# Scores ordered by halves of the queries, pair products spread over four groups, keys' rows kept in SBUF, and six unused products in the set-up of a one-core attention and expert kernel

## The diff under test

- Items run over the first half of the queries for all key tiles and heads of the group, then over the second half; before, the half changed every four items.
- The pair products 4 to 7 leave quads 11 to 14 of group 0 for group 1 (quad 0), group 2 (quad 1) and group 3 (quads 12 and 13), with their copies on VectorE.
- The copies `kn`, `kr`, `k1` and `k2` of the set-up go from VectorE to ScalarE. The keys' rows `kr` stay in SBUF, and their store to DRAM and the waits for it go.
- `again` puts six products of 128x512 f32, whose results nobody reads, among the set-up's instructions on TensorE.

```diff
+    PAIRS = {(1, 0): 4, (2, 1): 5, (3, 12): 6, (3, 13): 7}
...
     def place_of(item):
-        return item // GITEMS, item % GITEMS // 8, item % 8 // 4, item % 4
+        return item // GITEMS, item % (GITEMS // 2) // 4, item % GITEMS // (GITEMS // 2), item % 4
...
-            sp.wait_ge(kr_copied, 1)
-            sp.dma_start(g.kr_rows, kr[XR0:XC0, :]).then_inc(kr_saved, 16)
...
                 grp, kt, c, slot = place_of(item)
-                if item % GITEMS in (0, 4):
+                if item % (GITEMS // 2) == 0:
                     pe.wait_ge(qf_ready, 2 * grp + 1 + c)
...
                 pe.wait_ge(consts_ready, 1)
-                pe.wait_ge(pair_copied, KT)
+            if initial and grp in (0, 1):
+                pe.wait_ge(pair_copied, 5 + grp)
...
+            if initial and grp == 2:
+                pe.wait_ge(pair_copied, KT)
             pick = chosen[:].rearrange("p t e -> p (t e)")
...
-            if k == KT // 2:
+            if k == 4:
                 pe.wait_ge(u_read, 4)
+            if k == 5:
+                pe.wait_ge(xT_copied, 4)
+            if k == 6:
+                pe.wait_ge(u_read, 10)
...
+        def again(n, bank):
+            for _ in range(n):
+                pe.matmul(PS[:, bank, :], kmov[:, 0, 0:4].rearrange("p h r -> p (h r)"),
+                          kmov[:, 1].rearrange("p h r -> p (h r)"), start=True, stop=True)
...
-                if at in (11, 12, 13, 14):
-                    pair_product(at - 7)
+            if initial and (grp, at) in PAIRS:
+                pair_product(PAIRS[grp, at])
...
             weights_and_keys()
+            again(3, UB)
             turn_tokens(0, 0, 0)
             turn_tokens(0, 1, 1)
+            again(1, UB)
             turn_keys(0, 2)
             pe.wait_ge(kq_in, 16 * NA)
             pe.wait_ge(kr_copied, 1)
             own_scores(0, 4)
+            again(1, UB)
         query_product(0, 0)
+        if initial:
+            again(1, 3)
         query_product(0, 1)
...
             exponents(0)
+            act.wait_ge(pe_step, 4)
+            act.copy(kn[XR0:XC0], PS[XR0:XC0, 4, :].rearrange("p (h r) -> p r h", h=H)[:, 0:NA]).then_inc(kr_ready, 1)
+            act.copy(g.kr, PS[XR0:XC0, 4, :]).then_inc(kr_copied, 1)
+            act.wait_ge(pe_step, 5)
+            act.copy(k1[:], PS[0:PART, 6, :]).then_inc(k_halved, 1)
+            act.wait_ge(kres_ready, 1)
+            act.copy(k2[:], kres[:]).then_inc(k_halved, 1)
...
-            dve.wait_ge(pe_step, 4)
-            dve.tensor_copy(kn[XR0:XC0], PS[XR0:XC0, 4, :].rearrange("p (h r) -> p r h", h=H)[:, 0:NA]).then_inc(kr_ready, 1)
             tokens_shifted(0)
-            dve.tensor_copy(kr[XR0:XC0, :], PS[XR0:XC0, 4, :]).then_inc(kr_copied, 1)
             tokens_varied(0)
             tokens_normal(0)
+            dve.wait_ge(k_halved, 1)
+            dve.scalar_tensor_tensor(kres[:], k1[:], g.part_c[0:PART, 0:1], PS[0:PART, 6, :], ALU.mult, ALU.add).then_inc(kres_ready, 1)
             tokens_split(0)
-            dve.wait_ge(pe_step, 5)
-            k_rows = PS[0:PART, 6, :]
-            link(dve.tensor_copy(k1[:], k_rows))
-            link(dve.scalar_tensor_tensor(kres[:], k1[:], g.part_c[0:PART, 0:1], k_rows, ALU.mult, ALU.add))
-            link(dve.tensor_copy(k2[:], kres[:]))
+            dve.wait_ge(kres_ready, 1)
+            dve.wait_ge(k_halved, 2)
             dve.scalar_tensor_tensor(g.krb[0:PART, 0, :], k2[:], g.part_c[0:PART, 1:2], kres[:], ALU.mult, ALU.add)
...
+            if initial and grp in (1, 2):
+                pair_after(3 + grp)
             if grp == (1 if initial else 0):
...
-            if initial and grp == 0:
-                pairs_last()
+            if initial and grp == 3:
+                pair_after(6)
+                pair_after(7)
             if grp >= 2:
                 weigh(grp - 2)
...
+        few = held("few", [P, H * PART // 2 + DE])
+        g.kr = few[XR0:XC0, 0:H * PART]
-        g.woT_s, g.bt_ext, g.bcT = held("woT_s", [P, 2, DE]), held("bt_ext", [NB, DE]), held("bcT", [P, 2, NB])
+        g.woT_s, g.bt_ext, g.bcT = held("woT_s", [P, 2, DE]), few[0:NB, H * PART // 2:], held("bcT", [P, 2, NB])
```

More of the change, by code:

```diff
@@ L135, in attention @@
     mod_i, mod_sel, tri_f = early("mod_i", [P, P], I32), early("mod_sel", [P, P]), early("tri_f", [P, P])
-    kn, kr = early("kn", [XC0, NA, H]), early("kr", [XC0, H * PART])
+    kn = early("kn", [XC0, NA, H])
     xtok = late("xtok", [P, KT, QROWS])
@@ L147, in attention @@
     const_ready, gathered = sem("const_ready"), [sem(f"gathered{b}") for b in range(NBATCH)]
-    kr_ready, kq_in, kr_copied, kr_saved = sem("kr_ready"), sem("kq_in"), sem("kr_copied"), sem("kr_saved")
+    kr_ready, kq_in, kr_copied, k_halved = sem("kr_ready"), sem("kq_in"), sem("kr_copied"), sem("k_halved")
+    kres_ready = sem("kres_ready")
     dve_out, pe_step, va_zeroed, xq_set = sem("w_dve_out"), sem("w_pe_step"), sem("va_zeroed"), sem("xq_set")
@@ L317, in sync @@
             sp.wait_ge(heads_in, 16 * (NBATCH - 1))
-            sp.wait_ge(kr_saved, 16)
         for k in range(2):
@@ L692, in gpsimd @@
             pool.wait_ge(qf_ready, 1)
-            pool.wait_ge(kr_saved, 16)
         for grp in range(GROUPS):
@@ L1165, in pairs_first, with pair_after @@
                 pair_blocks(k + 2)
[L1167 to L1171, removed]
+        def pair_after(k):
+            pair_out(k)
+            if k + 2 < KT:
+                pair_blocks(k + 2)
         if initial:
@@ L1273, in row_maxima @@
     u_s, rmax = tmp("u_s", [P, HG, 4, P]), tmp("rmax", [P, NT, H])
-    kr = tmp("rm_kr", [XC0, H * PART])
-    kr_back = sem("rm_kr_back")
     zeroed, replicated, u_mm, u_copied = sem("rm_zeroed"), sem("rm_replicated"), sem("rm_u_mm"), sem("rm_u_copied")
@@ L1283, in sync @@
             sp.dma_start(xTr[32 * k:32 * k + NA, :], g.xT[XR0:XC0, 0:T]).then_inc(replicated, 16)
-        sp.dma_start(kr[XR0:XC0, :], g.kr_rows).then_inc(kr_back, 16)
         sp.wait_ge(replicated, 64)
-        sp.wait_ge(kr_back, 16)
     def vector(dve):
@@ L1332, in tensor @@
         pe.wait_ge(replicated, 64)
-        pe.wait_ge(kr_back, 16)
         with pe.Fori(0, NBATCH) as b:
@@ L1339, in tensor @@
                 for k in range(HG):
-                    last = pe.matmul(PS[:, 0, P * k:P * k + P], kr[XR0:XC0, P * k:P * k + P], xtile[XR0:XC0, 0, :],
+                    last = pe.matmul(PS[:, 0, P * k:P * k + P], g.kr[:, P * k:P * k + P], xtile[XR0:XC0, 0, :],
                                      start=True, stop=True)
@@ L1591, in tower @@
         g.xrows = nc.dram_tensor("xrows", (T, XW), I32, kind="Internal").ap()
-        g.kr_rows = nc.dram_tensor("kr_rows", (NA, H * PART), F32, kind="Internal").ap()
         g.slots = nc.dram_tensor("slots", (TROWS * P, 1), I32, kind="Internal").ap()
@@ L1613, in tower @@
         g.xT = held("xT", [QROWS, T])
-        g.woT_s, g.bt_ext, g.bcT = held("woT_s", [P, 2, DE]), held("bt_ext", [NB, DE]), held("bcT", [P, 2, NB])
+        few = held("few", [P, H * PART // 2 + DE])
+        g.kr = few[XR0:XC0, 0:H * PART]
+        g.woT_s, g.bt_ext, g.bcT = held("woT_s", [P, 2, DE]), few[0:NB, H * PART // 2:], held("bcT", [P, 2, NB])
         g.rt_s, g.bo_col, g.bo_s = held("rt_s", [P, 2, E]), held("bo_col_s", [P, 2]), held("bo_s", [1, D])
         g.m_rep, g.j_mask = held("m_rep", [P, H, NA]), held("j_mask", [P, 2, NJ])
-        g.krb, g.pat, g.xq = held("krb", [P, 2, H * PART], BF16), held("pat", [H, H * PART], BF16), held("xq", [P, T], BF16)
+        g.krb, g.pat, g.xq = held("krb", [P, 2, H * PART], BF16), few[0:H, 0:H * PART // 2].bitcast(BF16), held("xq", [P, T], BF16)
         g.ak = held("ak", [P, T], BF16)
```

## What the kernel has to compute

```python
def reference(x, coeff, bases, lbias, Wv, bv, Wo, bo, router, w13, w2):   # x: ids, 4 x 1024
    # token embedding: four bases mixed by a softmax of the token's coefficients
    h = einsum('bsn,nd->bsd', softmax(coeff[x]), bases + lbias) * sqrt(256) + lbias[2] * 0.1
    # attention with q = k = v, 16 heads of 16
    p = (layernorm(h) @ Wv.T + bv).reshape(b, s, 16, 16).transpose(0, 2, 1, 3)
    attn = softmax(einsum('bhqd,bhkd->bhqk', p, p) / 4)
    h = h + (einsum('bhqk,bhkd->bhqd', attn, p) -> b, s, 256) @ Wo.T + bo
    # experts: 8, the best 2 for each token, 256 -> 2 x 512 -> 256
    y = layernorm(h)
    best, idx = top_k(y @ router, 2);  w = softmax(best)
    gate, up = split(ragged_dot(y sorted by expert, w13));  hidden = silu(gate) * up
    return h + scatter_add(ragged_dot(hidden, w2) * w)
```

## Where the time went without the edit

| | |
|---|---|
| time, median of 3 runs | 868.72 us (867.3 to 871.92) |
| the profiled execution | 866.93 us, span 865.1 us |
| mean granted clock of TensorE | 0.948 |
| TensorE (PE) busy | 768.3 us, 89% of the span |
| ScalarE (ACT) busy | 545.0 us, 63% |
| VectorE (DVE) busy | 502.8 us, 58% |
| GpSimd (POOL) busy | 355.6 us, 41% |
| set-up, up to the first exponents | 0 to 33.1 us |
| attention | 33 to about 545 us, experts behind it |

### One profiled run, no edit

How to read it: one execution, slowest core, us unless ns; L and a number is a source line. 1 busy time by engine, 2 the same in 40 slices (tenths; PEclk the granted TensorE clock), 3 DMA queues, 4 the chain that set the end, 5 groups by cost and what they waited for, 6 DMA issues and landing times.

```text
span 865.1 us, 16575 instructions
## 1 busy us (share of the span) xinstructions
PE 768.3 (89%) x5249; PEld 300.2 (35%) x5250; DVE 502.8 (58%) x1575; ACT 545.0 (63%) x515; POOL 355.6 (41%) x305
## 2 busy tenths in 40 slices
PE   3699998989998999999999998289999999999992
PEld 2233222222222222222222222135555555555551
DVE  7634557546667557765755478854555555555540
ACT  0458997989997999989999997212222222222220
POOL 6760000330353232142123217256666666666652
PEclk9589998999999999999999999589999999999997
DMA  2030101242104101210110124359999999999973
GB/s 41 2 95 2 38 3 47 23 40 63 49 13 38 49 13 37 75 34 17 49 50 26 26 74 99 88 107 167 158 164 160 159 161 158 165 157 156 167 118 41
DMA packets 141363, 67.72 MB, mean 78 GB/s; under 512 B 114823, under 2 KB 136985, under 8 KB 141295
## 3 DMA queue, kind: packets, MB, share of 16 engines
q1 hardware_dynamic: 125262, 49.33, 29.2%
q0 software_dynamic: 16032, 17.55, 14.1%
HBM read 22.52 MB, written 17.57 MB: 46 GB/s over the span
## 4 chain that ended last, share of the span: by engine, by line
PE 72%; DVE 16%; ACT 5%; issue 5%; POOL 1%; DMA 0%; SPq 0%; ACTq 0%; DVEq 0%; POOLq 0%
PE PS L360 21%; PE PS L1471 19%; PE PS L1480 10%; PE PS L348 10%; ACT shared L759 5%; PE PS L403 2%; DVE room L795 2%; DVE room L789 2%; PE PS L380 2%; PE PS L404 2%; DVE room L787 2%; PE PS L446 1%; DVE room L791 1%; PE PS L335 1%; PE PS L387 1%
## 5 line engine op out<-in xcount | busy, mean ns | idle before, releaser
L759 ACT ACTIVATE shared<-PS 128x1536 f32<-128x1536 f32 x342 | 465.2, 1519 | 42.0 <-PE PS L348 41.1
L360 PE MATMUL PS<-shared,va 128*32 128x512 f32 x2048 | 280.4, 620 | 5.1 <-DVE room L1244 4.7
L638 POOL DMA_INDIRECT slots<-pair_no,room x60 | 59.9, 998 | 357.2 <-DVE room L916 343.3
L1471 PE MATMUL PS<-w_p,room 128*128 x816 | 186.7, 379 | 0.1
L348 PE MATMUL PS<-room,ak 32*128 32x512 bf16 x1024 | 137.7, 395 | 16.5 <-ACT shared L759 11.7
L1521 ACT ACTIVATE shared<-PS 128x512 f32<-128x512 f32 x68 | 40.6, 597 | 162.9 <-PE PS L1471 162.9
L1437 POOL DMA_INDIRECT out<-room,idx_tok x68 | 111.3, 1637 | 66.4 <-ACT room L1526 35.0
L1552 DVE SCALAR_TENSOR_TENSOR shared<-shared,room,PS 128x512 f32<-128x512 f32 x68 | 50.8, 748 | 124.0 <-ACT shared L1521 124.0
L348 PEld LDWEIGHTS PS<-room,ak 32*128 32x128 bf16 x1024 | 33.4, 91 | 218.9 <-ACT shared L759 169.6
L1471 PEld LDWEIGHTS PS<-w_p,room 128*128 128x128 f16 x816 | 79.8, 98 | 82.9 <-issue 0.6
L1480 PE MATMUL PS<-shared,room 128*128 x816 | 101.1, 273 | 8.2 <-issue 7.5
(11 more groups left out here) (279 smaller groups left out, 605.9 us busy)
## 6 DMA issues: line engine op xcount, KB each, us to landing
room<-w SPq DMA_DIRECT2D x24, 512.0 KB, 4.9
xrows<-room SPq DMA_DIRECT2D x16, 258.0 KB, 3.3
out<-room SPq DMA_DIRECT2D x16, 256.0 KB, 7.0
room<-room SPq DMA_TRANSPOSE x135, 4.0
room<-xrows,idx_tok POOLq DMA_INDIRECT x68
out<-room,idx_tok POOLq DMA_INDIRECT x68
slots<-pair_no,room POOLq DMA_INDIRECT x60
xT<-xT SPq DMA_DIRECT2D x3, 256.0 KB, 4.3
```

Of the source, the lines that this page charges most:

```text
L360: last = pe.matmul(PS[32 * slot:32 * slot + 32, ACC, :], g.va[:, KT * (grp // HG) + kt, c, :], prob[:, (4 * quad + slot) % (RING * WIDE), ...
L638: pool.indirect_dma_start(g.slots, bass.IndirectOffsetOnAxis(pos_i[:, grp % 2, 2 * k + kk:2 * k + kk + 1].bitcast(U32), 0), g.pair_no[:, t ...
L759: act.activation(prob[:, at:at + n, :].rearrange("p n q -> p (n q)"), PS[:, buf:buf + n, :].rearrange("p c q -> p (c q)"), ACT.Exp).then_i ...
L1471: last = pe.matmul(PS[:, up_bank(k) + half, :], xsT[:, k, 2 * a + c, :], g.w13_p[:, w, c, ds(e, 1), FF * half:FF * half + FF].rearrange("p ...
```

## Forecast, written ahead of the run

From the first scores on, TensorE and ScalarE were taken as nearly even, TensorE deciding at low clock or with extra work. Gains of 3.5 + 1.3 + 2 + 1 = 7.8 us gave 861 us, range 852 to 869.

## On the chip

About level: a run takes 0.48% more time than it did.

The change makes the kernel slightly slower: 871.29 us (median of 42 runs, 865.41 to 880.7) against 866.93 us of the kernel before measured with it (861.68 to 877.03, 42 runs). The ratio is 1.0048, 95% interval 1.003 to 1.0065. I had forecast 861 us.

A forecast was written before the change was run, and what follows sets the result against it.

The forecast's parts named there:

- The clock: First sums, 37.9 to about 51.5 us: at full clock about 7 us shorter, given half a chance, 3.5 us.
- the risk: Before the first sums: between the six added products TensorE still waits for VectorE, so the clock got half a chance.
- The set-up: Before the first scores: net 0 from added products and moved copies; about 2 us shorter at high clock, counted as 1.
- The fear that the products hold up the transposes: Set-up: another product in front of the keys' transposes can add up to 2.1 us at low clock.
- The order by halves: At the second exponent: it no longer waits for the second half of the query features, 1.3 us gained.
- The pair products: TensorE-limited stretch, 54 to 80 us: four products of about 1.1 us each leave, 2 us gained net.
- the half that I had allowed: Groups receiving the pair products: TensorE busy 55.48 of 60 there, so about half the time comes back.
- four copies leave VectorE, net 0: Set-up: four copies leaving VectorE offset the added products' cost on TensorE, net 0.
- The rival of the prediction: Clock 0.50 past 50 us, keys 4 us late, seventh pair product's wait drops clock in fourth group: 873 us; slower, 0.08.

## Looking back

### Why the prediction was wrong

I forecast 861 us, a gain of about 8, as the sum of four terms: a clock that rises earlier, a wait less by the order of halves, pair products taken out of a stretch that TensorE limits, and a set-up counted as 1 us shorter, in which moving four copies from VectorE to ScalarE and six unused products on TensorE were to cancel out. The kernel got 0.5% slower (871.29 us, ratio 1.0048, 1.003 to 1.0065), outside the range of 852 to 869 us.

The main cause is the part that the sum had written off as nothing: the copies of the keys on ScalarE together with the keys' rows kept in SBUF. Put alone into the kernel before, this part makes the first exponent 1.8 us earlier and the kernel 1% slower (870.39 us against 862.36, ratio 1.0101, 1.007 to 1.0131). Where the changed kernel loses its lead is one place. Near 170 us, 140 us behind the changed code, VectorE and ScalarE stop although the products of TensorE that they wait for are recorded as ended: VectorE for 7.37 us in the kernel with this part alone and 7.32 us in the changed one, and both go on together at 174.8 us there. Eleven kernels were run, seven with this part and four without it. In all seven with it, the two waits end with a signal of TensorE that is on record 3.9 to 10.7 us behind the end of its product, where the median signal of a score or a sum follows within 0.05 us. TensorE runs dry behind them, and its granted clock is 0.50 from 175 to 186 us, where the kernel before had 0.91. The 21 exponents around the stop take 34.6 to 40.6 us in the seven and 28.8 to 32.3 us in the four. The rest of the change is a gain against this part: with it the ratio is 1.0048 instead of 1.0101. The rest without the keys' part was not run, so what it would gain by itself is not known.

How this part, the keys' part for short, brings the stop on stays open. It changes three things at once: where the instructions of VectorE, ScalarE, SyncE and GpSimd lie in their streams, where tensors lie in SBUF, and, with one tensor less, perhaps where they lie in DRAM. For the first speaks that the stop meets VectorE between the same two instructions in five of the seven kernels and three instructions further in the other two, while the time at which VectorE stops varies from 164.3 to 170.1 us. The Trainium skill, "Runtime: NRT & Kernel Launch", section "Instruction fetch mechanics", says that an engine's instructions stream in by blocks of 16 KiB, 256 instructions, over a DMA queue that its sequencer drives, mostly hidden. The trace shows such packets (35 of queue 8, 0.57 MB), one of them within the stop; that an engine lacked instructions it does not show. Against this idea, the changed kernel's packet (170.61 to 171.57 us) ended 3.2 us before the engines went on, and in three of the seven kernels no instruction packet is on record within the stop. No kernel was run that moves the streams alone.

Two other explanations were not tested either. One is the lead itself: just ahead of the stop, at the 85th exponent, the seven kernels are 2.8 to 7.2 us ahead of the kernel before and the other four at most 0.7, so a lead separates them as well as the keys' part does. The other is the recording. The records of semaphore updates (the signals by which engines tell each other that work is done) pause here: in the seven kernels for 4.6 to 10.1 us, from between 164.4 and 169.7 us on, and in three of the four for 2.3 to 4.6 us, from 177 us on; elsewhere in the attention up to 160 us no pause is over 1.1 us. The engines run on into the pause: in the kernel before it lasts from 177.30 to 181.94 us and TensorE works until 181.7; in the changed one it begins at 167.29 and TensorE works until 169.8, the last time on sums that read an exponent whose own signal, due at 168.36, has no record before 176.22. So records were missing for signals that had arrived; how late TensorE's signals really were, and whether the recording holds the engines, no run shows.

What the stop is not, was shown. It is not the pair products moved to group 3: with them back in group 0 the stop was 11.12 us and the ratio 1.0095. It is not the burst of DMA at the end of that group: with the store of rows and the weight piece put off, two packets in 14 us were left and VectorE still stopped for 4.78 us; and with the pair products alone moved, a DMA share of 1.10 from 172 to 178 us came with no stop. The traffic may lengthen it. The length of the stop does not order the times: the kernel before, rid of its own stop of 2.04 us, measured the same (0.9997, 0.9974 to 1.002), and the changed kernel measured 1.0097 with a stop of 5.62 us against 1.0048 with 7.32. That each kernel's loss is its stop is therefore argued from the one stretch in which the traces part; the split by the keys' part the timed runs show by themselves, with ratios of 1.0048 to 1.0101 in the seven and 0.9986 to 1.001 in the four.

Now the four terms.

The clock, 3.5 us as half a chance of 7. In the stretch it was claimed for, it gave nothing: the first sums ran at 1.94 us again, and from them to the first at full clock took 15.36 us (33.09 to 48.45), against 15.31 before (37.89 to 53.20). From 34 to 46 us the granted clock was 0.50 with TensorE busy throughout. The waits between the unused products, which the prediction named as the risk, were there, 1.16 and 0.35 us among them, and the clock had fallen (mean granted clock 0.60 from 26 to 30 us, 0.83 from 30 to 34, 0.50 from then on).

The set-up, counted as 1 us. It gave 3.4 us: first exponent at 29.7 us instead of 33.1. Without the unused products it is 31.3, so they give 1.6 us and the keys' part 1.8. The unused products did not raise the clock: it was at 1.00 from 15.6 us, before the first of them at 16.08, and without them it rose too, at 16.8. They kept it there, until 25.8 us instead of 20.2. So the first six passes took 0.46 us each, and the tokens' transposes 1.08 us instead of 1.95. The fear that the products hold up the transposes was unfounded: these start at 19.77 us with them and at 19.87 without.

The order by halves, 1.3 us. The first sums came 4.8 us earlier and the first exponent 3.4, so 1.4 us are its own: right in the trace, and with the old order put back the first sums come 1.65 us later again (34.74 us) and the first exponent 0.2 (29.95). In timed runs it can't be told from nothing (with the old order 1.0058, with the new 1.0048, intervals overlapping).

The pair products, 2 us. In group 0 they freed TensorE as said (busy 23.67 of 26 us from 54 to 80 instead of 25.79), and the lead grew to 6.9 us. Groups 2 and 3 then gave 2.8 us back, two waits of 1.26 and 0.96 us of ScalarE among it, more than the half that I had allowed. Alone the spread had a lead of 3.5 us at the 43rd exponent, gave 2.8 of it back by the 85th, and measured 0.9986 (0.9962 to 1.0011), about 1 us. In the changed kernel it was worth more, 1.0048 against 1.0095 without, or 4 us; the shorter stop (7.32 us against 11.12) could be the reason, which is not shown.

So the step that failed is "four copies leave VectorE, net 0": it priced the part by its durations. They were even better than priced, and yet the part alone cost 1% of the time. The clock term (3.5 us, in its stretch 0) and the pair products (2 us, alone about 1) were too large besides. The rival of the prediction was 873 us, by a clock at 0.50 until after 50 us, products that delay the keys by 4 us, and a seventh pair product whose wait lets the clock drop again in the fourth group. It hit the size, the low clock of the first sums and the drop in group 3, but by luck: nothing was delayed (the first exponent came 3.4 us earlier), the clock rose again at 46.3 us, and the drop came without that pair product as well, behind a stop of 11.12 us.

### What to carry to other kernels

Follow the lead by milestones through the whole run (here every 21st exponent): a gain of 7 us at 100 us was a loss of 4 at 200, and totals, shares and the costliest groups hid both. When a well-priced change misses, put each part alone into the kernel before; here the part that looked harmless was slower by itself than the whole change. And where several waits end at the same moment with their producers long done, look up the semaphore updates that end them: here they were one engine's signals, recorded several us late, and moving the work around them changed the stop's length (4.78 to 11.12 us) and did not remove it.

### What the runs showed of the hardware

- VectorE and ScalarE stopped together, VectorE for 4.78 to 11.12 us, and went on within 0.04 to 0.06 us of each other. The profile puts the waits down to "remote"; the updates that end them are TensorE's, on record 3.9 to 10.7 us behind the modelled ends of the products that they signal, against a median of under 0.05 us for scores and sums. In one case (4.78 us) no data DMA was in flight.
- A DMA share of 1.10 with only 54 GB/s moved (172 to 178 us, pair products alone) did not hinder the engines: ScalarE was busy for all 6 us.
- Behind a wait of TensorE of 6.47 us (169.80 to 176.27) the granted clock was 0.50, the lower of its two levels, from 175 to 186 us, with TensorE busy 9.73 of 11 us.
- The granted clock was at 1.00 from 15.6 us, ahead of the six unused products, and with them it stayed there until 25.8 us; without them it rose at 16.8 and fell at 20.2. Passes took 0.46 us at that level. From 34 to 46 us it was 0.50 again.
